# A pre-norm layer of causal attention and a 32-expert MoE on 8 cores: row list by one-hot products on TensorE, casts held until x is read, norm evictions one group later, values two steps behind exp

## The chip, the cores and the metric

One Trainium2 chip, 8 NeuronCores, one program on all of them. The four sequences are shared by pairs of cores: a core owns 2048 of the 4096 rows of its sequence (alternating tiles of 128 rows) and reads the other 2048 for keys and values. No data passes between cores. The metric is the device time of the slowest core in microseconds (us). TensorE is PE, VectorE is DVE, ScalarE is ACT, GpSimd is POOL and SyncE is SP.

## The reference, cut to what matters

```
n  = layernorm(x)                                   # x: [4, 4096, 1024], eps 1e-5
kv = (n @ w_kv_down) @ w_kv_up                      # rank 128, then k and v: 16 heads x 64
q  = n @ w_q
y  = softmax(causal(q k^T / 8)) v                   # per head
x  = x + y @ w_out
n  = layernorm(x)
out = x + shared(n) + sum over the 6 chosen of 32 experts of weight * expert(n)
      # expert and shared: (silu(n Wg) * (n Wu)) Wd; experts 512 wide, shared 1024 wide
      # chosen: top 6 of softmax(n @ router^T) + bias, weights normed over the 6
```

## The kernel before, in words

Every engine runs one fixed list of instructions; semaphores tie the lists together. Nothing is planned at run time, so the order of the lines is the order of the work on each engine, and a wait holds everything behind it on that engine. The stages, with what each engine does:

**1. Norm and latent (`att_dve`, `att_act`, `att_pe`).** DVE first fills constant rows of the key, query and value buffers (L347 to L355, ten memsets, semaphore `c_ones`). 32 tiles of x (128 rows, 512 KB each) come over SP's queue into 8 buffers; tile `it` is issued when tile `it-8` is normed (`pa_xn`). They are handled in 8 groups of four: DVE takes the statistics (L380), ACT the square root and then the normed bf16 tile (L325), PE transposes it (L231), DVE evicts the transpose (L368). In a group DVE waits for its own four transposes before it starts the statistics of the next. PE forms the rank-128 latent (L222), which DVE evicts two groups later (L374).

**2. Projections of head pair 0.** 24 tiles in the order of `_projection`: 8 of k (L245), then q, v, m, v four times (q L249 with 8 matmuls, m L255 a row that holds the softmax shift, v L259). They use two PSUM halves; `project` waits until the tile before last is evicted (`pj_ev`). All evictions are DVE's (`evict_projection`, L400), and a tile of k takes three instructions (L407 to L409).

**3. The attention loop.** 8 head pairs of 72 steps (`IPP`), 576 in all. In step g PE issues `scores(g+2)` (L273), `values(g-1)` (L290) and a part of the projections of the next head pair (`sub_at`); ACT does `exp(g)` (L337, L342) into one of four p buffers; DVE masks the diagonal steps (L444), evicts a finished unit (L451, L452), inverts the sums (L456) and evicts projections. `values(g-1)` waits for the mask of its step.

**4. Output projection, residual, second norm, router (`ffn_pe`, `ffn_dve`).** When step 504 of 576 is reached, SP issues 16 loads of x (L206, 8 MB) for the residual. PE projects tile t (L698), DVE adds x to it (L917, which waits for load t). Groups of four again: statistics, norm, transpose (L710), router product (L686).

**5. The shared expert and the routing table.** Four row blocks `tb`; in each, 8 times gate and up (`shared_gu`, L735 and L745), then down (L760). DVE computes the top 6, ranks and the table of 127 blocks of 128 rows between its own multiplications (L944) and additions (L951). `posu` is the place of each of the 2048x6 choices in a list of 127x128 places. **The row list:** POOL writes it to HBM with 96 scattered DMAs of 128 4-byte elements (`ids`, L1154), each 12th waiting for one before. In SP's list, ahead of the output rows of tile 12, SP waits for all of them, loads the list (`idl`) and an identity (`idfn`), and PE transposes it (L784) ahead of the last four down products. Gathered rows (`xl`) and weight slots are fetched by POOL after that: its list there goes in the order dispatch, slot 1 (after the rows of tiles 6 to 11 are stored), slot 2 (after the rows of tiles 12 to 15 are stored), slot 3, four `xl` gathers, slots 4 to 6.

**6. The block loop.** 127 blocks of 128 gathered rows through an expert (L835, L841, L814). **7. Combine:** each tile gathers its 6 rows and adds them (L1139).

**The casts.** The weights come as f32; POOL's queue casts them to bf16 in HBM: the shared ones in one DMA (L495), then 64 DMAs, gate-up (L506, 4 MB read) and down of each of the 32 experts, four in flight, each waiting for the one four before (`pre`). POOL starts on them when 20 tiles are normed (L494). SP waits for the last of them before it loads slot 0, and POOL before its first gather.

Of the kernel before, what the change touches and what calls it, by code (L numbers as in the profile page):

```python
# [20 lines left out]
I32 = mybir.dt.int32  # L21
# [35 lines left out]
IPP = 72  # L57


def _projection():  # L60
# [11 lines left out]
def build_nc():  # L72
# [7 lines left out]
    d_idf = nc.dram_tensor("identf", [128, 128], F32, kind="ExternalInput").ap()  # L80
# [9 lines left out]
    d_fill = nc.dram_tensor("idfill", [NBLK, 128], F32, kind="ExternalInput").ap()  # L90
# [5 lines left out]
    d_ids = nc.dram_tensor("ids", [NBLK * 128, 1], F32, kind="Internal").ap()  # L96
# [21 lines left out]
    pbuf = [at(f"p{i}", 65536 + 2048 * i, 1024, BF16) for i in range(4)]  # L118
    absq = at("absq", 106496, 512, BF16)
# [30 lines left out]

    c_id = sem("c_id")
    c_msk = sem("c_mask")
# [6 lines left out]
    fill_done = sem("fill_done")  # L159
# [49 lines left out]
    def att_pe():  # L209
# [28 lines left out]
        def project(p, k):  # L238
            n, kind, c, s, last = SUBS[k]
            out = pj[n % 2]  # L240
            seq = 24 * p + n
            if s == 0 and seq >= 2:
                TEN.wait_ge(pj_ev, seq - 1)
# [8 lines left out]
            elif kind == "m":  # L252
                TEN.wait_ge(k_mx, p + 1)
                TEN.wait_ge(pj_ev, seq - 1)
                ins = TEN.matmul(out[0:65, 0:512], kmx[:, 0:65], absq[:], start=True, stop=True)  # L255
# [8 lines left out]
        def scores(g):  # L264
            p, h, quarter, u, kind, j, first, last = ITS[g]
            if g % IPP == 0:
                TEN.wait_ge(pj_ev, 24 * (p + 1))
# [11 lines left out]
        def values(g):  # L279
            p, h, quarter, u, kind, j, first, last = ITS[g]  # L280
            if MASKED[kind]:
                TEN.wait_ge(d_msk, mcount[g])
            else:
                TEN.wait_ge(a_exp, g + 1)
            if first and u >= 2:
                TEN.wait_ge(d_o, u - 1)
            n = len(PIECES[kind])
            for m, (ks, dj, w, off) in enumerate(PIECES[kind]):
                col = (ks * 16 + j + dj) * 192 + h * 64
                ins = TEN.matmul(obank[u % 2][:, 512 - w:512], vb[p % 2][:, col:col + 128],  # L290
                                 pbuf[g % 4][:, off:off + w], start=(first and m == 0), stop=(last and m == n - 1))
# [5 lines left out]
        for k in range(NSUB):  # L297
            project(0, k)
        TEN.wait_ge(c_ones, 1)
        scores(0)  # L300
        scores(1)
        for g in range(NIT):
            if g + 2 < NIT:
                scores(g + 2)
            if g >= 1:
                values(g - 1)
# [3 lines left out]
        values(NIT - 1)  # L310
# [3 lines left out]
    def att_act():  # L314
# [14 lines left out]
        SCA.wait_ge(pa_tp, 32)  # L329
        for g in range(NIT):  # L330
            p, h, quarter, u, kind, j, first, last = ITS[g]
            SCA.wait_ge(s_done, g + 1)
            if g >= 4:
                SCA.wait_ge(v_av, g - 3)
            src = pbS[:, (g % 2) * 1024:(g % 2 + 1) * 1024]
            if kind == "diag1":
                SCA.activation(out=pbuf[g % 4][:].rearrange("p (s k) -> p s k", s=2)[:, :, 0:384],  # L337
                               in_=src.rearrange("p (s k) -> p s k", s=2)[:, :, 0:384],
                               func=AF.Exp).then_inc(a_exp, 1)
            else:  # L340
                w = 768 if kind == "diag2" else 1024
                SCA.activation(out=pbuf[g % 4][:, 0:w], in_=src[:, 0:w], func=AF.Exp).then_inc(a_exp, 1)  # L342

    def att_dve():
        VEC.memset(eps[:], 1e-5)
        VEC.memset(kmx[:], 0.0)
        for s in range(2):  # L347
            VEC.memset(kaug[s][1][0:64, :], 0.0)
# [960 lines left out]
```

## Time and profile before

| | before |
|---|---|
| runs (us) | 2547.69, 2492.16, 2492.82; median 2492.82 |
| profiled execution | 2499.5 us, span of core 7 (slowest) 2498.5; cores 2452.0 to 2498.5 |
| busy, share of span | PE 69%, DVE 48%, ACT 34%, POOL 24% |
| head pairs 0 to 7 on core 7 | first score product 343.0, x loads for the residual from 999.7, last exp 1072.7 |
| shared expert | first gate product 1209.8, last 1425.2 |
| block loop | first product 1508.4, last 2269.8 |
| combine | last addition 2494.5 |

Times inside the execution are counted from the start of the core's span, and all rows are of core 7 unless they say otherwise. A group of instructions has its count, its busy time or its durations, and what the engine waited for just ahead of it. "PE pbt L784 <- DMA idfn" is a wait of PE at line 784 that ended with that DMA. PEclk is the TensorE clock that was granted, as a share of full speed. The DMA share is the busy share of the core's 16 DMA engines; GB/s is what they moved.

### The profile page before, as it was taken

Reading aid. Unit: us, or ns where it says so; the run is one execution under the profiler, and the core shown is the slowest. Engines: PE = TensorE matmul, PEld = TensorE weight load, DVE = VectorE, ACT = ScalarE, POOL = GpSimd, SP = SyncE. Lnnn points to the kernel's source line nnn. Section 1 sums busy time; section 2 is a strip of 40 time slices with the busy share of each in tenths; the row PEclk is TensorE's granted clock in tenths of the full one; section 3 lists DMA queues with packets and bytes.
Section 4 is the critical chain, followed back from the end, with each engine's and each line's share of the span. In section 5 each row is a group of like instructions: output and inputs, shape, how many; then the busy total and the mean of one; then the engine's idle time right before and its main releaser. Section 6 shows DMA issues by size and latency. Waiting matters only on the chain.

```text
span 2498.5 us, 33759 instructions; the slowest of 8 cores (2452.0 to 2498.5 us)
## 1 busy us (share of the span) xinstructions
PE 1727.6 (69%) x9373; PEld 832.0 (33%) x9373; DVE 1194.6 (48%) x2194; ACT 843.9 (34%) x928; POOL 602.9 (24%) x646
## 2 busy tenths in 40 slices
PE   1400269789789789956778528999999999994000
PEld 1200024334334334323433214555555554552000
DVE  6510376876876876525662102333333333332556
ACT  1300028668668668822200002222222222221000
POOL 0000000000000000000043424454454444454542
PEclk9655569889889889978889868999999999997555
DMA  5899999999999999994099516888888888746997
GB/s 134 181 119 120 113 111 122 109 109 112 109 109 110 110 109 109 119 131 148 35 93 74 58 36 210 286 287 287 280 277 298 288 287 280 235 140 202 323 333 276
DMA packets 108039, 428.95 MB, mean 172 GB/s; under 512 B 42193, under 2 KB 42832, under 8 KB 96032
## 3 DMA queue, kind: packets, MB, share of 16 engines
q0 software_dynamic: 71984, 295.48, 64.2%
q1 hardware_dynamic: 35888, 131.31, 19.2%
q8 instruction: 97, 1.59, 0.3%
q14 instruction: 70, 0.57, 0.1%
HBM read 749.61 MB, written 194.89 MB: 378 GB/s over the span
## 4 chain that ended last, share of the span: by engine, by line
PE 49%; DMA 14%; DVE 14%; another core or an unknown queue 7%; issue 6%; ACT 4%; DVEq 4%; POOL 2%; ACTq 0%; POOLq 0%; SPq 0%
PE pbB L835 9%; PE pbB L841 9%; PE pbS L814 9%; DMA ids<-tab,posu 7%; PE pbS L273 6%; PE pbB L290 5%; DMA cb<-ys,posu 5%; ACT p L342 3%; PE pbt L794 2%; PE pbt L249 2%; DVE ls L456 2%; PE pbS L698 2%; POOL cb L1218 2%; DVE cb L1139 1%
## 5 line engine op out<-in xcount | busy, mean ns | idle before, releaser
L342 ACT ACTIVATE p<-pbS 128x1024 bf16<-128x1024 f32 (+1 forms) x512 | 494.1, 995 | 237.4 <-PE pbS L273 229.2
L290 PE MATMUL pbB<-p,v 128*128 128x512 bf16 (+3 forms) x1280 | 353.5, 369 | 62.8 <-DVE p L444 62.7
L273 PE MATMUL pbS<-q,k 65*128 65x512 bf16 (+7 forms) x1280 | 355.8, 370 | 5.6 <-ACT p L342 2.8
L885 ACT ACTIVATE ysb<-pbS,wsc 128x1024 f32<-128x1024 f32 x127 | 141.4, 1113 | 430.9 <-PE pbS L814 377.4
L1117 DVE TENSOR_TENSOR hmb<-pbB,hss 128x512 bf16<-128x512 f32 x127 | 87.9, 692 | 400.5 <-PE pbB L841 311.4
L835 PE MATMUL pbB<-wbytes,xT 128*128 x1016 | 241.4, 380 | 6.8 <-DVE xT L1109 2.1
L814 PE MATMUL pbS<-wbytes,hTb 128*128 x1016 | 240.0, 379 | 1.0 <-DVE hTb L1133 1.0
L841 PE MATMUL pbB<-wbytes,xT 128*128 x1016 | 240.0, 379 | 0.0
L1168 POOL DMA_INDIRECT wbytes<-wdn,idxw x126 | 124.5, 988 | 305.4 <-DVE wsc L1128 276.7
L231 PE MATMUL pbt<-idn,p 128*128 128x128 bf16 x256 | 26.5, 274 | 244.7 <-ACT p L325 243.6
L290 PEld LDWEIGHTS pbB<-p,v 128*128 128x128 bf16 x1280 | 123.7, 101 | 211.2 <-issue 112.0
L506 POOL DMA_DIRECT2D wgu<-wallg x32 | 16.0, 501 | 636.4 <-DMA wgu<-wallg 636.4
L1139 DVE TENSOR_TENSOR cb<-cb 128x1024 f32<-128x1024 f32 x96 | 117.6, 1225 | 103.6 <-DMA cb<-ys,posu 63.3
L273 PEld LDWEIGHTS pbS<-q,k 65*128 65x128 bf16 (+1 forms) x1280 | 117.0, 102 | 149.9 <-issue 104.7
L1154 POOL DMA_INDIRECT ids<-tab,posu x96 | 95.1, 991 | 296.2 <-DVEq L1051 192.9
L893 ACT ACTIVATE hss<-pbB 128x512 bf16<-128x512 f32 x127 | 75.8, 597 | 203.4 <-PE pbB L835 184.3
L1161 POOL DMA_INDIRECT wbytes<-wgu,idxw x126 | 124.8, 990 | 74.0 <-DMA yout<-xst 37.4
L841 PEld LDWEIGHTS pbB<-wbytes,xT 128*128 128x128 bf16 x1016 | 99.5, 98 | 120.2 <-issue 0.6
L1175 POOL DMA_INDIRECT xl<-xn,idsb x127 | 122.2, 963 | 49.6 <-issue 41.8
L835 PEld LDWEIGHTS pbB<-wbytes,xT 128*128 128x128 bf16 x1016 | 98.1, 97 | 102.7 <-issue 16.2
L1109 DVE COPY xT<-pbt 128x1024 bf16<-128x1024 bf16 x127 | 87.8, 691 | 81.4 <-PE pbt L794 68.2
L814 PEld LDWEIGHTS pbS<-wbytes,hTb 128*128 128x128 bf16 x1016 | 94.3, 98 | 91.2 <-issue 1.2
(161 smaller groups left out, 2089.0 us busy)
## 6 DMA issues: line engine op xcount, KB each, us to landing
wgu<-wallg POOLq DMA_DIRECT2D x32, 2048.0 KB, 58.3
ys<-ysb SPq DMA_DIRECT2D x127, 512.0 KB
wdn<-walld POOLq DMA_DIRECT2D x32, 1024.0 KB, 58.0
xstage<-xown SPq DMA_DIRECT2D x16, 512.0 KB, 8.0
xstage<-xoth SPq DMA_DIRECT2D x16, 512.0 KB, 12.2
xst<-xown SPq DMA_DIRECT2D x16, 512.0 KB, 101.0
yout<-xst SPq DMA_DIRECT2D x16, 512.0 KB, 2.7
cb<-yout SPq DMA_DIRECT2D x16, 512.0 KB, 11.2
```

What stands on the lines that cost most here:

```text
L273: ins = TEN.matmul(pbS[:, (g % 2) * 1024 + off:(g % 2) * 1024 + off + w], kaug[p % 2][h][0:rows, col:col + 128], qaug[p % 2][h][0:rows, (q ...
L290: ins = TEN.matmul(obank[u % 2][:, 512 - w:512], vb[p % 2][:, col:col + 128], pbuf[g % 4][:, off:off + w], start=(first and m == 0), stop= ...
L342: SCA.activation(out=pbuf[g % 4][:, 0:w], in_=src[:, 0:w], func=AF.Exp).then_inc(a_exp, 1)
L814: ins = TEN.matmul(pbS[:, y0 + n * 512:y0 + (n + 1) * 512], hTb[:, (i % 2) * 512 + c * 128:(i % 2) * 512 + (c + 1) * 128], w_cols(i, 2 * ( ...
L835: ins = TEN.matmul(pbB[:, 0:512], xT[:, xt0 + cc * 128:xt0 + (cc + 1) * 128], w_cols(i, 2 * cc * 1024), start=(cc == 0), stop=(cc == 7))
L841: ins = TEN.matmul(pbB[:, 512:1024], xT[:, xt0 + cc * 128:xt0 + (cc + 1) * 128], w_cols(i, 2 * (cc * 1024 + 512)), start=(cc == 0), stop=( ...
L885: SCA.activation(out=ysb[:, (i % 2) * 1024:(i % 2 + 1) * 1024], in_=pbS[:, (i % 2) * 1024:(i % 2 + 1) * 1024], func=AF.Copy, scale=wsc[:, ...
L1139: ins = VEC.tensor_tensor(out=cb[:, b0:b0 + 1024], in0=cb[:, b0:b0 + 1024], in1=cb[:, b0 + (k + 1) * 1024:b0 + (k + 2) * 1024], op=ALU.add)
L1154: GPS.indirect_dma_start(out=d_ids[:, :], out_offset=bass.IndirectOffsetOnAxis(ap=posu[:, t * 6 + k:t * 6 + k + 1], axis=0), in_=tab[:, 18 ...
L1161: GPS.indirect_dma_start(out=wsl[:, s * WROW:s * WROW + 8192], out_offset=None, in_=d_wgu[:, :], in_offset=bass.IndirectOffsetOnAxis(ap=id ...
L1168: GPS.indirect_dma_start(out=wsl[:, s * WROW + 8192:(s + 1) * WROW], out_offset=None, in_=d_wdn[:, :], in_offset=bass.IndirectOffsetOnAxis ...
L1175: GPS.indirect_dma_start(out=xlf[:, b * ROWP // 2:(b * ROWP + ROW) // 2], out_offset=None, in_=d_xn[:, :], in_offset=bass.IndirectOffsetOn ...
```

## The change

- **Casts**: POOL starts the cast DMAs when 26 tiles are normed, not 20. SP waits for expert 0 alone (`cast_wait`) ahead of slot 0, and each gather of block j for the experts 0 to j.
- **Constant rows**: the ten memsets move from DVE to POOL, behind its three first loads and ahead of the `wq` load.
- **Norm**: DVE evicts the transposes of a group after the statistics of the next (`evict_xT` of 4b-4 to 4b-1 in group b), and the latents three groups later, not two.
- **Projections**: the order is now k, q0, q1, m0, q2, m1, q3, m2, m3 and then all of v, for every head pair; |q| has two buffers. For head pair 0 ACT evicts half of each k and q and all of v (`evict_first`, semaphore `pj_act`), and the first two score products go ahead of v.
- **Values**: `values(g-2)` in step g, not `values(g-1)`, with five p buffers (`LAG`, `NP`); DVE's handling of finished units moves by one step as well.
- **Row list**: the fill of the list, the 96 scattered DMAs, the loads of list and identity and the transpose are gone. DVE splits `posu` into block and lane, and for each of the 96 columns of choices it makes two 128x128 f32 one-hot matrices, one scaled by the row number; PE multiplies them and adds them up in PSUM (96 f32 matmuls, 127 columns). Five of them stand behind each `shared_gu(j)` from j = 12 to 30, the last behind j = 31. DVE makes them behind `shared_mul(j)`, in four buffers.

```diff
     tiles = [("k", c) for c in range(8)]
-    for c in range(4):
-        tiles += [("q", c), ("v", 2 * c), ("m", c), ("v", 2 * c + 1)]
+    tiles += [("q", 0), ("q", 1), ("m", 0), ("q", 2), ("m", 1), ("q", 3), ("m", 2), ("m", 3)]
+    tiles += [("v", c) for c in range(8)]
...
             if g + 2 < NIT:
                 scores(g + 2)
-            if g >= 1:
-                values(g - 1)
+            if g >= LAG:
+                values(g - LAG)
...
+        for n in range(16):
+            evict_first(n)
+        SCA.wait_ge(c_ones, 1)
+        for n in range(16, 24):
+            evict_first(n)
...
-            if b >= 2:
-                evict_lat(b - 2)
+            if b >= 3:
+                evict_lat(b - 3)
...
-            for it in range(4 * b, 4 * b + 4):
-                evict_xT(it)
-        evict_lat(6)
-        evict_lat(7)
+            if b >= 1:
+                for it in range(4 * b - 4, 4 * b):
+                    evict_xT(it)
+        for it in range(28, 32):
+            evict_xT(it)
+        for b in range(5, 8):
+            evict_lat(b)
...
+        for s in range(2):
+            GPS.memset(kaug[s][1][0:64, :], 0.0)
+            GPS.memset(qaug[s][1][0:64, :], 0.0)
+            GPS.drain()
+            GPS.memset(kaug[s][0][64:65, :], 1.0)
+            GPS.drain()
+            GPS.memset(vb[s][:].rearrange("p (t c) -> p t c", c=192)[:, :, 64:128], 1.0)
+        GPS.drain()
+        for s in range(2):
+            GPS.memset(kaug[s][1][0:1, :], 1.0)
+        GPS.drain().then_inc(c_ones, 1)
         GPS.wait_ge(pa_xn, 8)
...
-        GPS.wait_ge(pa_xn, 20)
+        GPS.wait_ge(pa_xn, 26)
...
+    def cast_wait(eng, e):
+        for q in range(4):
+            if 2 * e + 1 >= q:
+                eng.wait_ge(pre[q], 16 * ((2 * e + 1 - q) // 4 + 1))
+
+    def list_part(j):
+        return range(max(5 * (j - 12), 0), max(min(5 * (j - 11), 96), 0))
...
-            if t == 12:
-                for q in range(12):
-                    SYN.wait_ge(disp[q], 16 * 8)
-                SYN.dma_start(out=idl[0:NBLK, :], in_=d_ids.rearrange("(b p) o -> b (p o)", p=128)).then_inc(id_in, 16)
-                SYN.dma_start(out=idfn[:], in_=d_idf[:, :]).then_inc(id_in, 16)
...
-                for q in range(4):
-                    SYN.wait_ge(pre[q], 16 * 16)
+                cast_wait(SYN, 0)
...
+        def list_mm(j):
+            for n in list_part(j):
+                TEN.wait_ge(r_oh, n + 1)
+                TEN.matmul(pbt[:, 0:256].bitcast(F32)[:, 0:NBLK], ohl[n % 4][:], ohb[n % 4][:, 0:NBLK],
+                           start=(n == 0), stop=(n == 95)).then_inc(r_acc, 1)
...
                 shared_gu(tb * 8 + hc)
+                list_mm(tb * 8 + hc)
...
-                TEN.wait_ge(id_in, 32)
-                TEN.transpose(pbt[:, 0:256].bitcast(F32)[:, 0:NBLK], idl[0:NBLK, :],
-                              idfn[0:NBLK, 0:NBLK]).then_inc(r_idT, 1)
...
+        def list_rows(j):
+            for n in list_part(j):
+                if n >= 4:
+                    VEC.wait_ge(r_acc, n - 3)
+                VEC.tensor_scalar(out=ohl[n % 4][:], in0=tab[:, 208:336], scalar1=lanf[:, n:n + 1],
+                                  scalar2=tab[:, 185 + n // 6:186 + n // 6], op0=ALU.is_equal, op1=ALU.mult)
+                VEC.tensor_scalar(out=ohb[n % 4][:], in0=tab[:, 208:336], scalar1=blkf[:, n:n + 1],
+                                  scalar2=None, op0=ALU.is_equal).then_inc(r_oh, 1)
...
                 shared_mul(tb * 8 + hc)
+                list_rows(tb * 8 + hc)
...
-        for t in range(16):
-            for k in range(6):
-                n = t * 6 + k
-                if n >= 12:
-                    GPS.wait_ge(disp[n % 12], 16 * (n // 12))
-                GPS.indirect_dma_start(
-                    out=d_ids[:, :],
-                    out_offset=bass.IndirectOffsetOnAxis(ap=posu[:, t * 6 + k:t * 6 + k + 1], axis=0),
-                    in_=tab[:, 185 + t:186 + t], in_offset=None).then_inc(disp[n % 12], 16)
...
             s = j % NSLOT
+            if j < 32:
+                cast_wait(GPS, j)
```

## Rows read from the trace of the kernel before

**Rows 1.** The page, the span in 40 slices (62.5 us each): GB/s moved by DMA

```profile
GB/s 134 181 119 120 113 111 122 109 109 112 109 109 110 110 109 109 119 131 148 35 93 74 58 36 210 286 287 287 280 277 298 288 287 280 235 140 202 323 333 276
```

**Rows 2.** Chain of waits that ended last, a piece of the list stretch: start, us, what

```profile
1265.75 27.04 DMA ids<-tab,posu
```

**Rows 3.** Line 506, the casts: durations ns min/median/max, first and last issue us

```profile
L506 POOL DMA_DIRECT2D wgu<-wallg x32: 498/498/524, 106.9 to 1055.3; - x32
L506 POOL DMA_DIRECT2D wdn<-walld x32: 497/497/522, 107.4 to 1065.9; - x32
```

**Rows 4.** Stretches near the casts' end: busy by engine, PEclk, DMA share, GB/s

```profile
1110.00:1114.00 4.00, 0.00 (x0) 0.00 (x0) 0.94 (x1) 0.00 (x0) 0.00 (x0) 0.50 0.71 83
...
1122.00:1126.00 4.00, 0.00 (x0) 0.00 (x0) 0.75 (x1) 0.00 (x0) 0.00 (x0) 0.59 0.97 317
```

**Rows 5.** Waits: engine, line, released by: us in total, times, longest

```profile
DVE ast L380 <- DMA xstage<-xoth: 129.8, 4, 34.2
```

**Rows 6.** Line 206, residual loads of x: all; then landing of the first nine

```profile
L206 SPq DMA_DIRECT2D xst<-xown x16: 328/894/44501, 999.7 to 1125.3; - x16
...
DMA to landing us min/median/max: 41.4/124.6/127.2
```

**Rows 7.** Timeline of DVE at the residual: start, us, operation [idle before, releaser]

```profile
1113.06 1.23 DVE L917 TENSOR_TENSOR xst<-pbS,xst 128x1024 f32<-128x1024 f32 x1 [27.53 <-DMA xst<-xown]
...
1166.92 1.23 DVE L917 TENSOR_TENSOR xst<-pbS,xst 128x1024 f32<-128x1024 f32 x1 [2.23 <-PE pbS L698]
...
1191.31 1.23 DVE L917 TENSOR_TENSOR xst<-pbS,xst 128x1024 f32<-128x1024 f32 x1 [2.23 <-PE pbS L698]
```

**Rows 8.** Timeline, first gate product of the shared expert

```profile
1209.82 1.89 PE L735 MATMUL pbS<-yT,wsh 128*128 128x512 bf16 x8
```

**Rows 9.** Core 3: lines 206 and 735, first and last start

```profile
L206 SPq DMA_DIRECT2D xst<-xown x16: 328/873/61008, 984.0 to 1121.9; - x16
...
L735 PE MATMUL pbS<-yT,wsh x256: 376/379/631, 1206.9 to 1386.6; 128*128 128x512 bf16 x128
```

**Rows 10.** Timeline of DVE in the first norm: statistics of groups 0, 4 and 5

```profile
36.20 4.84 DVE L380 BATCH_NORM_STATS2 ast<-xstage 128x6 f32<-128x512 f32 x8 [0.19 <-issue]
...
94.50 4.83 DVE L380 BATCH_NORM_STATS2 ast<-xstage 128x6 f32<-128x512 f32 x8
...
110.46 4.83 DVE L380 BATCH_NORM_STATS2 ast<-xstage 128x6 f32<-128x512 f32 x8
```

**Rows 11.** Stretches of one head pair: busy PE, PEld, DVE, ACT, POOL, then as rows 4

```profile
627.00:659.00 32.00, 20.35 (x87) 8.66 (x86) 30.51 (x52) 14.95 (x17) 0.99 (x2) 0.79 1.01 110
659.00:721.00 62.00, 57.30 (x311) 26.68 (x310) 39.08 (x77) 52.61 (x57) 1.99 (x4) 1.00 0.99 108
```

**Rows 12.** Timeline of the shared expert: down, block 1's start, up and gate, last addition

```profile
1254.92 1.89 PE L760 MATMUL pbB<-wsh,smidn 128*128 128x512 bf16 x8 [1.43 <-DVE xst L951]
...
1270.28 3.19 PE L735 MATMUL pbS<-yT,wsh 128*128 128x512 bf16 x8
...
1395.63 1.89 PE L745 MATMUL pbS<-yT,wsh 128*128 128x512 bf16 x8
...
1397.36 1.89 PE L735 MATMUL pbS<-yT,wsh 128*128 128x512 bf16 x8
...
1493.54 0.69 DVE L951 TENSOR_TENSOR xst<-pbB,xst 128x512 f32<-128x512 f32 x1 [1.03 <-PE pbB L760]
```

**Rows 13.** Waits of PE between 1207 and 1510

```profile
PE pbt L784 <- DMA idfn<-identf: 49.6, 1, 49.6
PE pbB L760 <- issue: 18.8, 3, 12.0
```

**Rows 14.** Small f32 work: line 1082 (busy us, mean ns), line 784 (weights, product)

```profile
L1082 DVE SCALAR_TENSOR_TENSOR slotf<-rel3f,tab 128x127 f32<-128x127 f32 x4 | 0.9, 282 | 0.0
...
L784 PEld LDWEIGHTS pbt<-idfn,idl x1: 182/182/182, 1477.6 to 1477.6; 127*128 127x128 f32 x1
L784 PE MATMUL pbt<-idfn,idl x1: 446/446/446, 1477.6 to 1477.6; 127*128 127x127 f32 x1
```

More of the change, by code:

```diff
@@ L149, in build_nc, with evicted, act_evicted @@
         sub_at[1 + (k * 64) // NSUB].append(k)
+    def evicted(p, n):
+        if n < 0:
+            p, n = p - 1, n + 24
+        return min(n + 1, 16) if p == 0 else 16 + 24 * (p - 1) + n + 1
+    def act_evicted(n):
+        return sum(1 for kind, c in PT[:n + 1] if kind != "m")
     c_id = sem("c_id")
+    pj_act = sem("pj_act")
     c_msk = sem("c_mask")
@@ L284, in values @@
                 TEN.wait_ge(a_exp, g + 1)
+            if g % IPP == 0:
+                TEN.wait_ge(pj_ev, evicted(p, 23))
+                if p == 0:
+                    TEN.wait_ge(pj_act, act_evicted(23))
             if first and u >= 2:
@@ L290, in values @@
                 ins = TEN.matmul(obank[u % 2][:, 512 - w:512], vb[p % 2][:, col:col + 128],
-                                 pbuf[g % 4][:, off:off + w], start=(first and m == 0), stop=(last and m == n - 1))
+                                 pbuf[g % NP][:, off:off + w], start=(first and m == 0), stop=(last and m == n - 1))
             ins.then_inc(v_av, 1)
@@ L296, in att_pe @@
         TEN.wait_ge(w_q, 16)
-        for k in range(NSUB):
+        first_v = NSUB - 8
+        for k in range(first_v):
             project(0, k)
@@ L301, in att_pe @@
         scores(1)
+        for k in range(first_v, NSUB):
+            project(0, k)
         for g in range(NIT):
@@ L309, in att_pe @@
                     project(g // IPP + 1, k)
-        values(NIT - 1)
+        for g in range(NIT - LAG, NIT):
+            values(g)
         TEN.wait_ge(w_out, 16)
@@ L432, in evict_projection @@
                 VEC.tensor_copy(dst, src[:, 0:512].rearrange("p (t a d) -> p t a d", t=4, a=2)).then_inc(pj_ev, 1)
-        for n in range(24):
+        for n in range(16):
             evict_projection(0, n)
@@ L466, in att_dve @@
         VEC.wait_ge(c_msk, 16)
-        for g in range(NIT + 8):
+        for g in range(NIT + 9):
             if g < NIT:
                 mask(g)
-            if g - 1 >= 0 and (g - 1) in ends:
-                evict_unit(ends.index(g - 1), g - 1)
+            if g >= LAG and (g - LAG) in ends:
+                evict_unit(ends.index(g - LAG), g - LAG)
             for b in range(32):
-                e = ends[2 * b + 1]
-                if 2 <= g - e <= 5:
-                    invert(b % 2, g - e - 2)
-                if g - e == 6:
+                e = ends[2 * b + 1] + LAG
+                if 1 <= g - e <= 4:
+                    invert(b % 2, g - e - 1)
+                if g - e == 5:
                     finish(b)
@@ L563, in build_nc @@
     slott = at("slott", C0 + 5344, 128, I32)
-    idl = at("idl", C0 + 7392, 128, F32)
-    idfn = at("idfn", C0 + 7904, 128, F32)
+    ohl = [at(f"ohl{i}", C0 + 6368 + 1024 * i, 128, F32) for i in range(4)]
+    ohb = [at(f"ohb{i}", C0 + 6880 + 1024 * i, 128, F32) for i in range(4)]
+    blki = at("blki", 68608, 96, I32)
+    lani = at("lani", 69120, 96, I32)
+    blkf = at("blkf", C0 + 10880, 96, F32)
+    lanf = at("lanf", C0 + 11296, 96, F32)
     idsb = at("idsb", C0 + 5856, 128, U32)
@@ L594, in build_nc @@
     x1_out = [sem(f"x1_out{g}") for g in range(3)]
-    disp = [sem(f"disp{q}") for q in range(12)]
+    r_oh = sem("r_oh")
+    r_acc = sem("r_acc")
     slot_in = sem("slot_in")
@@ L1181, in slot_gather @@
             dn_gather(j)
-        for q in range(4):
-            GPS.wait_ge(pre[q], 16 * 16)
         GPS.wait_ge(r_tab, 1)
```

97 lines of the change are left out of this document (57 added, 40 removed).

## The prediction

> **What bounds the kernel now.** I read the span in slices first. From the second slice to the eighteenth DMA moves a flat 109 to 134 GB/s after the first reads of x at 181, then comes a hole (35 to 93), then 280 and more in the block loop [rows 1]. The flat stretch is the casts: they are issued from 106.9 to 1065.9 us [rows 3]. The reader is to see two things in what other transfers do beside them. In the first norm a tile of x that waits behind the casts takes up to 34 us, four of them 130 us together [rows 5]. At the residual it is the same: of the loads issued at 999.7 the first lands after 41 us, the third after 113 (DVE goes on at 1113.1), which is about 35 us for each 512 KB tile [rows 6, 7]. When the casts end, the rate goes from 83 to 317 GB/s [rows 4] and the other twelve tiles are no obstacle any more. I put the moment from which loads flow at 1122.
>
> So the first half has two tracks: the engines (norm, attention) and the casts, and they meet at the residual. Core 3 shows which one decides: it reaches the residual loads at 984.0, 15.7 us ahead of core 7, and its shared expert starts at 1206.9, only 2.9 us ahead [rows 6, 8, 9]. Attention is not what sets the start of the shared expert; the casts are. The second half is one track: the shared expert with the row list (in the chain of waits a piece of 27 us for the scattered DMAs, and five more like it [rows 2]), the block loop, the combine.
>
> **The casts' end.** In the old kernel casts took from 106.9 to 1122, that is 1015 us, and x waiting beside them did not slow them as far as the flat rate tells [rows 1], so I keep 1015. The new start is tile 26 normed. DVE's first statistics are at 36.2 [rows 10], behind ten memsets; without them they start when x lands, about 9. A group takes 16.0 us (94.5 to 110.5 [rows 10]); with the evictions of the last group ready, DVE keeps 5.4 of statistics, 0.7 latent, 1 for the root, and about 3.8 for four evictions of which two wait for PE: 11. Six groups after a first one that is complete at 15, plus two tiles: 84. Reading 26 tiles and three weight loads, 16.4 MB at 181 GB/s [rows 1], takes 91. I take 87. The casts then end at 87 + 1015 = 1102, 20 us earlier. "Later" in tiles is earlier in time. Bounds: 80 and 100.
>
> **Norm, projections, attention** (how early the engines reach the residual). The waits for x go: 136 with one of 5.9. The memsets give 27, the shorter groups some 30. Head pair 0's projections lose a third of DVE's work on k and q and hide v's evictions on ACT: 9. Values two steps behind remove PE's waits for masks, but of a head pair's 94 us the first 32 are full of DVE work (30.5 of 32 busy, PE 20.4) and in the other 62 PE is busy 57.3 [rows 11]; the same instructions remain, so I take 1 to 2 us for each head pair, 12 in all (bounds 0 and 40). v at the end of a head pair's projections makes steps there lighter and those with q heavier: nothing, at most 5 lost. Together about 210 us. This is not a gain: it moves the residual loads from 999.7 to 790 and the end of attention from about 1084 to 874, still under the casts. Tiles land at 831 and every 35 us after it, the eighth at 1076; the ninth comes with the casts' end at 1102.
>
> **From there to the shared expert.** The first two groups of four are done under the casts. The third is added tile by tile, 3.5 us each, until 1114; the fourth 24.4 us later (1166.9 to 1191.3 [rows 7]); the first gate product 18.5 us behind the last addition (1191.3 to 1209.8 [rows 7, 8]): 1157, against 1209.8. **Gain 53 us.** Of 210 us that the engines win, 157 are spent waiting for tiles of x; what is left is 20 us of earlier casts and 33 us of work that used to follow the casts and now lies beside them. The three loads of shared weights (6 MB) stand behind x in SP's queue as before, and flow with it.
>
> At this place the Trainium skill (DMA: Bandwidth & Descriptors, "Queues, rings and completion order") has a rule that speaks for more: each DMA engine takes the queues that have work in turn, packet by packet. Taken as an even split it is the third rival below; the rows above show about one part in eight for x (15 of some 120 GB/s).
>
> **The shared expert and the row list.** The old stretch from the first gate product to the last addition is 1494.2 - 1209.8 = 284 us [rows 8, 12]. A group of eight products takes 1.73 [rows 12], a row block 24 of them, 41.5, four 166; row block 0 takes 60.5 (1209.8 to 1270.3), 19 more for routing, and the table adds about 7 in block 1. So 192 without the list; the other 92 are the wait for the identity, 49.6 [rows 13], and holes of PE that nothing in the trace releases, 18.8 at the down products among them [rows 13], all inside the dispatch. I take them as its cost and as gone.
>
> The new list: PE may not start gate j+1 before its list products of j, and these wait for DVE, which makes the one-hots only behind the multiplication of j, which waits for PE's up of j. Nothing overlaps. From the issue of up: the multiplication ends after 2.6 us (1.9 for the products, 0.7 on DVE), then five pairs of DVE instructions at 0.20 each by line 1082 (four in 0.9 [rows 14]), 2.1, then the last product with weights, 0.2 to 0.6: 5.2, where the next gate came after 1.73. That is 3.5 us, 19.2 times: 67. PE idles 1.4 us in each, so I add 10 for stretches at the lower clock (the granted clock is 0.79 where PE is busy 20 of 32 us, 1.00 in the other stretch [rows 11]). Bounds: 45 if DVE takes half as long, 119 in the rival. So 192 + 77 = 269: **gain 15.** The four small conversions ahead of `r_pos` (1 us) fall beside down products.
>
> The product itself is priced by the f32 transpose, 0.45 us behind 0.18 of weights [rows 14]. DVE needs 0.41 a row, so PE can just keep up. The Trainium skill (FP8 and Floating Point Precision, "TensorE Precision Notes") says that a true f32 product passes four times through the array; if the transpose is one pass and the product four, the pace would be PE's, the gain of 15 would be lost and the time by it would be 2440.
>
> **The rest.** After the last addition nothing moves: POOL's gathers of slots 2 and 3 and of the first rows still stand behind the stores of tiles 12 to 15, so block 0 comes 14 us after it as now. In SP's list the wait at tile 12 is gone, which frees nothing that someone waits for. In POOL's list the memsets delay `wq`, needed at 115, and not `wkvd`; `cast_wait` finds all casts done, as the first gather comes two row blocks behind 1157. Block loop and combine stay. Sum against the profiled execution: 2499.5 - 53 - 15 = 2431.5; that execution is 6.7 above the median of the three runs, so 2425.
>
> **Rivals.**
> 1. *The list costs more than the dispatch gave.* For it: the chain PE, DVE, PE above, and a clock that falls where PE waits. PE at 0.63 a row makes 4.5 us a group, and a gate that starts at half clock 1.7 more: 6.2 x 19.2 = 119. Then 311 instead of 284, in all 2499.5 - 53 + 27, less 6.7: 2467. Against it: after 1.4 us of idle time at row block 0's down products eight products still take 1.9 us, full speed [rows 12]. Chance 0.20.
> 2. *The last tiles of x still fall behind the casts.* Tile 31 is issued at about 81, 6 us ahead of them. Four tiles at 34 us put attention 136 later; then four residual tiles land under the casts, all four groups follow them but one, and the shared expert starts 80 after 1102. 2456, less 6.7: 2450. Chance 0.12.
> 3. *x gets an even share beside the casts* (55 GB/s, 9.5 us a tile). Then the residual never waits, the shared expert starts 87 us after attention, at 961: 249 + 15 gained, 2229. Against it: both stretches where such loads were seen. Chance 0.03.
> 4. *Slower: POOL's memsets hold the casts.* They stand in POOL's list ahead of everything, and DVE took 27.8 us for them. No row shows POOL at such work. Each us beyond 87 delays the casts' end by one. At 3 times DVE's time nothing happens; at 5.6 times (155 us) the change is worth nothing; at 8 times (226) the time is 2564. Chance 0.05.
>
> **The numbers.** The forecast has 0.60 and by its bounds runs from 2390 to 2458: casts' start -7 to +13, list -22 to +15. With rivals 1 and 2 the range is 2380 to 2480. A change of this kernel can be told from none at 2%, that is below 2443. Of the forecast three quarters and a little lie there, with parts of 1 and 2 and all of 3: faster 0.62, same 0.34, slower 0.04.
>
> **What would show it.** Statistics of x without a wait over 6 us, last of them near 90; casts issued from about 87 and 20 us earlier at the end; first residual load issued near 790 but DVE waiting for x at line 917 for over 100 us in sum; the shared expert at 1157; 5.2 us from one up to the next gate from j = 12 on, with clock near 1; no hole over 5 us in PE there. I am wrong if residual tiles come faster than one in 30 us under the casts, if the casts' length changes by over 20 us, or if a list product takes over 0.6 us.

## The result, and where the time went

Before 2510.13 us median (2492.16 to 2547.69, 4 runs), after 2433.36 (2424.54 to 2536.31, 4 runs). The ratio is 0.9751 with a 95% interval of 0.9702 to 0.9799: faster by 2.5%. Ratios leave out executions in which one die ran at a lower clock; the medians here and below hold all of them. The profiled execution of the changed kernel took 2433.44 us; its slowest core is now core 1 (span 2432.1, the others 2399.3 to 2430.5).

The page of the changed kernel, TensorE's granted clock and the bytes moved in 40 slices of 60.8 us:

```profile
PEclk8789889889889975658999989999999999997555
GB/s 231 174 109 113 111 111 123 110 109 112 110 112 108 121 123 119 119 141 124 108 54 42 26 130 254 299 275 303 294 286 253 292 292 288 189 134 220 324 323 285
```

The flat stretch of the casts [rows 1] is still there; it starts with the third slice and ends in the eighteenth. The reader is to see how little has changed in it, though the engines' work inside has moved by over 200 us. The lines of the casts, of the statistics and of the residual loads on core 1 (durations, then first and last issue; they answer to [rows 3, 10, 6]):

```profile
L561 POOL DMA_DIRECT2D wgu<-wallg x32: 498/498/522, 86.4 to 1021.4; - x32
L561 POOL DMA_DIRECT2D wdn<-walld x32: 497/497/524, 86.9 to 1030.8; - x32
```

```profile
L416 DVE BATCH_NORM_STATS2 ast<-xstage x64: 674/676/696, 7.1 to 90.7; 128x6 f32<-128x512 f32 x64
```

```profile
L213 SPq DMA_DIRECT2D xst<-xown x16: 327/1130/89129, 789.0 to 1014.5; - x16
...
DMA to landing us min/median/max: 41.6/190.9/296.1
```

Statistics end at 90.7, where they ended at 280.3 on core 7 before. The residual loads are issued at 789.0 and not at 999.7. And then DVE waits for them, as the timeline of its line 980 shows (the same operation as in [rows 7]; the wait ahead of it stands in the brackets):

```profile
899.76 1.23 DVE L980 TENSOR_TENSOR xst<-pbS,xst 128x1024 f32<-128x1024 f32 x1 [27.20 <-DMA xst<-xown]
...
966.18 1.23 DVE L980 TENSOR_TENSOR xst<-pbS,xst 128x1024 f32<-128x1024 f32 x1 [27.18 <-DMA xst<-xown]
999.66 1.23 DVE L980 TENSOR_TENSOR xst<-pbS,xst 128x1024 f32<-128x1024 f32 x1 [32.26 <-DMA xst<-xown]
1032.03 1.22 DVE L980 TENSOR_TENSOR xst<-pbS,xst 128x1024 f32<-128x1024 f32 x1 [31.14 <-DMA xst<-xown]
1066.49 1.23 DVE L980 TENSOR_TENSOR xst<-pbS,xst 128x1024 f32<-128x1024 f32 x1 [33.24 <-DMA xst<-xown]
1090.23 1.23 DVE L980 TENSOR_TENSOR xst<-pbS,xst 128x1024 f32<-128x1024 f32 x1 [12.27 <-DMA xst<-xown]
```

One tile every 32 to 35 us, until the casts end: the rate (last column of the stretches, GB/s) then doubles within 4 us, as in [rows 4], where it rose between 1114 and 1122.

```profile
1082.00:1086.00 4.00, 2.28 (x11) 0.84 (x9) 0.00 (x0) 0.72 (x1) 0.00 (x0) 1.00 0.53 119
1086.00:1090.00 4.00, 0.00 (x0) 0.00 (x0) 0.00 (x0) 0.00 (x0) 0.00 (x0) 0.72 0.92 246
```

The first gate product comes at 1143.7. The sum from there, slowest core against slowest core and mean of the eight against mean (times of the first gate product; the other rows are lengths, "block loop" from the first to the last multiplication of DVE in it):

| us | core 7 before | core 1 after | difference | mean before | mean after | difference |
|---|---|---|---|---|---|---|
| first gate product | 1209.8 | 1143.7 | -66.1 | 1208.2 | 1148.4 | -59.8 |
| to the last addition of the shared expert | 283.7 | 270.0 | -13.7 | 267.6 | 270.7 | +3.1 |
| to the first block's multiplication | 20.3 | 26.2 | +5.9 | 21.9 | 23.5 | +1.6 |
| block loop | 758.3 | 766.7 | +8.4 | 746.4 | 747.1 | +0.7 |
| to the last addition of the combine | 222.4 | 221.5 | -0.9 | 222.3 | 221.3 | -1.0 |
| sum | | | -66.4 | | | -55.4 |

Two things can be read in it. All of the gain of an average core lies ahead of the shared expert. And the row list gained only where the old one was slow; in the mean of the eight cores it cost 3 us.

The step of the new list, from the timeline of PE on core 1 (L805 up, L814 list products, L826 down, L795 gate):

```profile
1249.84 1.24 PE L805 MATMUL pbS<-yT,wsh 128*128 128x512 bf16 x5
1252.83 2.27 PE L814 MATMUL pbt<-ohb,ohl 128*128 128x127 f32 x10 [1.75 <-DVE ohb L1129]
1254.93 15.66 PE L826 MATMUL pbB<-wsh,smidn 128*128 128x512 bf16 x64
```

and its two lines of DVE with PE's, from 1140 to 1420 (busy us, mean ns | idle before):

```profile
L814 PE MATMUL pbt<-ohb,ohl 128*128 128x127 f32 x192 | 43.7, 314 | 28.4 <-DVE ohb L1129 28.2
L1127 DVE TENSOR_SCALAR ohl<-tab,lanf 128x128 f32<-128x128 f32 x96 | 32.5, 338 | 0.0
...
L1129 DVE TENSOR_SCALAR ohb<-tab,blkf 128x128 f32<-128x128 f32 x96 | 26.9, 280 | 0.0
```

PE waits 28.2 us for the first one-hot pair of a step, 20 times, and then goes at DVE's pace: five rows in 2.27 us, 0.45 each. The 96 products are 192 instructions. From one gate to the next such a step takes 7.11 us, a bare one 3.45. The 64 down products follow in 15.66 us without a hole.

### The profile page after: what moved, and what is told of

Read it like the earlier page. It is cut to its first block, busy times and chain, and to the rows that moved or that the text cites. A ratio compares the mean times of both kernels' runs of the same rounds, so it can differ in the third digit from the quotient of the medians.

```text
span 2432.1 us, 34509 instructions; the slowest of 8 cores (2399.3 to 2432.1 us)
## 1 busy us (share of the span) xinstructions
PE 1766.5 (73%) x9564; PEld 859.5 (35%) x9564; DVE 1195.1 (49%) x2360; ACT 854.4 (35%) x948; POOL 535.2 (22%) x559
## 4 chain that ended last, share of the span: by engine, by line
PE 56%; DVE 14%; another core or an unknown queue 10%; DMA 8%; issue 5%; DVEq 3%; POOL 2%; ACT 1%; SPq 0%; ACTq 0%; POOLq 0%
PE pbB L898 9%; PE pbB L904 9%; PE pbS L877 8%; PE pbS L286 7%; PE pbB L307 7%; DMA cb<-ys,posu 5%; PE pbt L857 2%; DVE ls L501 2%; PE pbS L795 2%; PE pbS L805 2%; PE pbt L260 2%; PE pbt L814 2%; POOL cb L1286 2%; PE pbS L758 1%
## 5 line engine op out<-in xcount | busy, mean ns | idle before, releaser
L948 ACT ACTIVATE ysb<-pbS,wsc 128x1024 f32<-128x1024 f32 x127 | 141.5, 1114 | 432.4 <-PE pbS L877 377.8
L758 PE MATMUL pbS<-wout_sb,yT 128*128 128x512 bf16 x256 | 70.3, 442 | 112.7 <-DVE xst L980 112.7
L898 PEld LDWEIGHTS pbB<-wbytes,xT 128*128 128x128 bf16 x1016 | 98.3, 98 | 110.2 <-issue 26.2
L980 DVE TENSOR_TENSOR xst<-pbS,xst 128x1024 f32<-128x1024 f32 x16 | 19.4, 1220 | 210.2 <-DMA xst<-xown 194.4
```

The source lines that it names most:

```text
L758: ins = TEN.matmul(pbS[:, (t % 2) * 1024 + n * 512:(t % 2) * 1024 + (n + 1) * 512], yT[:, p * 2048 + t * 128:p * 2048 + (t + 1) * 128], wo ...
L898: ins = TEN.matmul(pbB[:, 0:512], xT[:, xt0 + cc * 128:xt0 + (cc + 1) * 128], w_cols(i, 2 * cc * 1024), start=(cc == 0), stop=(cc == 7))
L948: SCA.activation(out=ysb[:, (i % 2) * 1024:(i % 2 + 1) * 1024], in_=pbS[:, (i % 2) * 1024:(i % 2 + 1) * 1024], func=AF.Copy, scale=wsc[:, ...
```

## The experiments

My theory after the result: the start of the shared expert is set by the casts' end and the tiles of x that land beside the casts; attention and the list set little. The rivals: the list was worth its forecast, the hold of the casts did it all, or attention's gain counted directly. All eight cores of each run were read; the means:

| run | ratio (95%) | casts, last gate-up issue | residual loads issued | first gate product | to last addition | block loop |
|---|---|---|---|---|---|---|
| before | 1 | 1051.9 | 997.4 | 1208.2 | 267.6 | 746.4 |
| after | 0.9751 (0.9702, 0.9799) | 1026.0 | 790.7 | 1148.4 | 270.7 | 747.1 |
| new_all_but_list | 0.9817 (0.976, 0.9874) | 1025.8 | 790.8 | 1148.8 | 260.8 | 745.7 |
| old_with_new_list | 1.005 (0.9995, 1.0104) | 1051.2 | 994.4 | 1208.9 | 277.4 | 746.6 |
| old_hold_26 | 1.0087 (0.9933, 1.024) | 1070.7 | 862.7 | 1208.0 | 266.9 | 749.2 |
| new_hold_20 | 1.0019 (0.9926, 1.0112) | 1017.2 | 938.4 | 1169.2 | 270.8 | 760.3 |
| residual_in_cast_queue | not given | 1059.9 | 790.9 | 967.6 | 271.7 | 755.8 |
| residual_values_one_step | 0.8998 (0.8904, 0.9093) | 1061.0 | 786.7 | 964.7 | 272.6 | 748.6 |
| list_one_step_later | 0.9548 (0.9442, 0.9655) | 1023.7 | 790.3 | 1146.7 | 220.9 | 750.0 |
| residual_and_list | 0.8834 (0.8755, 0.8913) | 1059.9 | 790.8 | 967.6 | 223.5 | 756.7 |
| residual_on_two_queues | 0.9634 (0.9455, 0.9814) | 1030.8 | 790.1 | 1128.5 | 272.0 | 752.9 |
| two_casts_in_flight | 0.9751 (0.9591, 0.9911) | 1051.9 | 789.7 | 1145.5 | 270.8 | 747.3 |
| old_residual_in_cast_queue | 0.9805 (0.9606, 1.0004) | 1071.0 | 999.6 | 1174.6 | 253.1 | 748.0 |

**new_all_but_list**: the changed kernel with the old fill, 96 scattered DMAs, loads and transpose.

```diff
-                list_mm(tb * 8 + hc)
...
+                TEN.wait_ge(id_in, 32)
+                TEN.transpose(pbt[:, 0:256].bitcast(F32)[:, 0:NBLK], idl[0:NBLK, :],
+                              idfn[0:NBLK, 0:NBLK]).then_inc(r_idT, 1)
```

> The changed kernel with the old row list (scattered DMAs, list and identity loads, transpose) put back; all else changed. Theory (the gain is where the casts end and what lies beside them; the new list is worth 14 us): shared expert starts at 1144 as in the changed kernel, from there to the last addition 284 us as before instead of 271, about 2447 us, ratio to before 0.98. Rival (the gain is the dispatch that is gone): shared expert starts at 1144, but the holes grow again or were the real cost, over 2470, ratio 0.99 or more.

Measured 2445.16 us (2437.73 to 2453.09). The waits of PE for the old list, on core 1 and then on core 7:

```profile
PE pbt L851 <- DMA idfn<-identf: 53.1, 1, 53.1
```

```profile
PE pbt L851 <- DMA idfn<-identf: 81.2, 1, 81.2
```

On cores 0 to 3 the old list makes the shared expert 250 to 253 us long, on cores 4 and 5 256 and 264, on cores 6 and 7 it makes it 281; the new one takes 270 to 273 on every core. So the new list loses some 20 us where the old was quick and wins 10 where it was slow, and the metric, the slowest core, sees the 10 (12 in the medians, with intervals that overlap). In the mean of the cores the new list is 10 us the longer one in this kernel (270.7 against 260.8).

**old_with_new_list**: the kernel before with the new list only: one-hot rows of DVE and products of PE for dispatch, loads and transpose.

> The kernel before with the new row list alone. Theory: shared expert starts at 1210 as before, 271 us to the last addition instead of 284; slowest core 10 to 20 us faster, ratio 0.994. Cores that lost less to the dispatch gain nothing. Rival (the list is the gain): about 2430 to 2440, ratio 0.975.

Measured 2535.74 us (2500.09 to 2685.36). The new list alone is worth nothing here and may cost: on the mean core the shared expert takes 277.4 us against 267.6. The expected 0.994 was too good, because I had priced the old list from core 7 alone. It takes longer here than in the changed kernel (272 to 285 by core against 270 to 273), and the granted clock goes with it. PE's waits for one-hots are 27.9 us on cores 0 and 3 alike (28.2 on core 1 of the changed kernel). But the first 60 us of the shared expert have a granted clock of 0.76 to 0.78 on cores 2 to 5, the ones that take 280 to 285, and of 0.90 to 0.91 on the other four, which take 272 to 274. Eight products are 2.10 us from start to start on core 3 (first pair of lines, granted clock 0.78 there) and 1.73 on core 0 (second pair, 1.00):

```profile
1220.55 2.28 PE L746 MATMUL pbS<-yT,wsh 128*128 128x512 bf16 x8
1222.65 2.27 PE L736 MATMUL pbS<-yT,wsh 128*128 128x512 bf16 x8
```

```profile
1209.65 1.89 PE L746 MATMUL pbS<-yT,wsh 128*128 128x512 bf16 x8
1211.37 1.89 PE L736 MATMUL pbS<-yT,wsh 128*128 128x512 bf16 x8
```

Some 60 us at that pace cost about 10 us. Why the clock was lower on those four cores in this execution is open.

**old_hold_26**: the kernel before, its casts held as in the changed one.

```diff
-        GPS.wait_ge(pa_xn, 20)
+        GPS.wait_ge(pa_xn, 26)
```

> The kernel before with one number changed: casts start at 26 tiles normed instead of 20. Theory: casts start near 134 and end near 1137 to 1150; the waits for x in the first norm (136 us) go, attention ends 130 us earlier, and DVE waits for residual tiles for over 100 us instead; shared expert at 1190 to 1205 instead of 1210, ratio 0.992 to 1.0. Rival (attention sets the end, so the removed waits come out): 136 us faster, ratio 0.945.

Measured 2552.7 us (2497.13 to 2673.47), a ratio whose interval holds 1. The stages show it better. Statistics end at 145 and not at 280, the residual loads are issued 135 us earlier, the casts begin 29 us later, and the first gate product comes at 1208.0 against 1208.2. DVE's waits for x at the residual on core 7, 38.5 us before, take the 135 us up:

```profile
DVE xst L917 <- DMA xst<-xown: 181.8, 6, 34.5
```

The hold gives attention time and takes it from the casts. Alone it is worth nothing.

**new_hold_20**: the changed kernel with 26 put back to 20.

> The changed kernel with casts from 20 tiles normed, as before. Theory: casts start near 62 and end near 1062; at least four tiles of x fall behind them, attention ends 130 us later (about 1000), four residual tiles land under the casts; shared expert at 1140 to 1155, the time within 1% of the changed kernel. Rival (holding the casts is what gives the gain): 130 us slower than the changed kernel, about 2560.

Measured 2498.11 us (2478.41 to 2508.14): the expectation, within 1% of the changed kernel, missed. The casts start at 65 in place of 88, but their last gate-up is issued only 9 us earlier (1017.2 against 1026.0). And tiles of x now wait beside them in the norm, here on core 4:

```profile
DVE ast L416 <- DMA xstage<-xoth: 126.2, 6, 33.4
DVE ast L416 <- DMA xstage<-xown: 80.0, 6, 38.9
DVE xst L980 <- DMA xst<-xown: 20.9, 2, 20.6
```

The waits in the norm are 206 us there, so the residual loads go out at 977 and attention ends at 1059: tiles of x have no time left to land under the casts, and the four groups of the residual run behind the casts. First gate product 1169.7, 21 us later. That is rival 2 of the prediction, brought about by this edit. The block loop of this run was 13 us longer in the mean (769 and 791 on cores 7 and 5); no edit touches it, and this part of the 65 us between the medians stays unexplained.

**residual_in_cast_queue**: the changed kernel, its 16 residual loads and 3 loads of shared weights moved out of SP's list into POOL's queue, between the casts.

```diff
-        SYN.wait_ge(pj_done, 24 * 8)
-        SYN.wait_ge(s_done, IPP * 7)
-        for t in range(16):
-            SYN.dma_start(out=xst[:, t * 1024:(t + 1) * 1024], ...
+            if n == 46:
+                GPS.wait_ge(pj_done, 24 * 8)
+                GPS.wait_ge(s_done, IPP * 7)
+                for t in range(16):
+                    GPS.dma_start(out=xst[:, t * 1024:(t + 1) * 1024], ...
+            if n == 50:      # shared weights 0 and 1; 2 ahead of n == 53
```

> The changed kernel with the 16 residual loads of x and the three loads of shared weights taken out of SP's list and put into POOL's, between the casts of experts 22 to 26 (ahead of casts 46, 50 and 53), so that they share the casts' queue instead of running beside it. Theory (the residual waits because a load beside the casts gets one tile in 35 us): tiles land within 60 to 100 us of their issue at 789, DVE's wait for them falls from 194 us to under 30, shared expert at 960 to 985 instead of 1144, casts end later, at about 1150, and nothing waits for them: 2250 to 2290 us. Rival (the casts' end bounds the time whatever the order): shared expert early but the gathers wait for the casts, which end later; 2420 or more.

The two executions that a ratio would keep took 2251.76 and 2283.45 us, against 2433 for the changed kernel; the other four took 2430.69 to 2515.98, so that the median of the six is 2442.83. The stretch from 790 to 870 on core 1, first of the changed kernel, then of this one:

```profile
790.00:870.00 80.00, 75.34 (x359) 30.14 (x358) 43.06 (x81) 67.61 (x73) 2.00 (x5) 0.98 0.99 120
```

```profile
790.00:870.00 80.00, 76.51 (x367) 30.85 (x366) 41.89 (x81) 69.48 (x76) 10.35 (x20) 0.98 0.99 179
```

179 GB/s for 120, at the same busy share of 0.99. In the casts' own queue a tile lands 33 to 52 us after its issue, all 16 before DVE asks for the first at 872 (core 1):

```profile
DMA to landing us min/median/max: 33.4/41.4/51.6
```

DVE's line of the residual waits for no tile. The first gate product comes at 967.6, **181 us** earlier. The casts' last issue is 34 us later and is hidden. This is what the earlier attention was worth; in the changed kernel it was lost to tiles of x.

**residual_values_one_step**: the same with `LAG = 1`, values one step behind exp as before.

> residual_in_cast_queue with values one step behind exp again (LAG 1). Theory: attention is now on the path, so what the two steps give shows in the time: 5 to 12 us slower than residual_in_cast_queue. Rival (two steps give nothing, DVE's work sets these stretches): within 2 us of it.

Measured 2255.26 us (2244.26 to 2485.41). Waits of PE from 130 to 870 on core 7, with two steps and then with one:

```profile
PE pbt L251 <- DVE kmxp L446: 37.1, 22, 2.9
PE pbB L302 <- DVE p L484: 27.1, 32, 1.8
PE pbt L255 <- DVE kmxp L446: 11.6, 7, 1.7
```

```profile
PE pbB L302 <- DVE p L484: 66.9, 55, 3.3
PE pbt L251 <- DVE kmxp L446: 13.1, 7, 2.6
```

The wait for masks falls by 40 us, and the wait of the k and q projections for the eviction ahead of them rises by 36: DVE is the late engine in both, only another customer of it stands in line. From the first exp of the full-width line to the last it is 720.7 us with two steps and 716.8 with one. Two steps give nothing; if anything they cost 2 to 4 us, and the expected loss of 5 to 12 from undoing them missed.

**list_one_step_later**: four rows behind each step from j = 8, and PE's products of j only behind gate and up of j+1.

```diff
-        return range(max(5 * (j - 12), 0), max(min(5 * (j - 11), 96), 0))
+        return range(max(4 * (j - 8), 0), max(min(4 * (j - 7), 96), 0))
...
-                list_mm(tb * 8 + hc)
+                list_mm(tb * 8 + hc - 1)
+                if tb * 8 + hc == 31:
+                    list_mm(31)
```

> The changed kernel with four list rows a step from j = 8 on instead of five from j = 12, and PE's list products of j put behind gate and up of j+1, so that DVE makes the one-hots under them. Theory (3.66 us a step, of which 1.4 is PE waiting for DVE and 2.27 the products): 24 steps of 1.8 us, 44 instead of 70 us, last addition 25 to 30 us earlier, about 2406 us. Rival (DVE's pace sets it): no change.

Measured 2394.47 us (2379.77 to 2445.58). The same stretch of PE as above:

```profile
1250.38 1.89 PE L805 MATMUL pbS<-yT,wsh 128*128 128x512 bf16 x8
1252.10 1.05 PE L814 MATMUL pbt<-ohb,ohl 128*128 128x127 f32 x8
1252.99 3.62 PE L826 MATMUL pbB<-wsh,smidn 128*128 128x512 bf16 x16
```

No wait for DVE, and four rows in 0.89 us from start to start: **0.22 us a row**, not 0.45. From the first gate to the last addition it is 220.9 us instead of 270.7. So 50 of the list's 79 us over the 192 of the bare expert (the prediction's sum) were PE held by DVE's one-hots: 28 us of waits for the first of a step, and 22 (96 rows at 0.45 less 0.22) in which PE went at DVE's pace. The expected 25 to 30 us counted the waits alone.

**residual_and_list**: the two together.

> Both of the last two edits in one kernel. Theory: they add up, as they lie on different stretches of one path: 27 us below residual_in_cast_queue, 2225 to 2265 us. Rival: the earlier last addition is lost to gathers behind the casts.

Measured 2215.09 us (2200.13 to 2244.27), ratio 0.8834 to the kernel before (0.8755 to 0.8913): better than both kernels by far, and their gains add (first gate 967.6, then 223.5). The profile is of the slowest execution, 2244.27 us, in which core 3 had a block loop of 803 us.

**residual_on_two_queues**: the changed kernel, tiles 1, 3, 5 and 7 of the residual issued from ACT's list at step 504.

```diff
+            if g == IPP * 7:
+                SCA.wait_ge(pj_done, 24 * 8)
+                for t in (1, 3, 5, 7):
+                    SCA.dma_start(out=xst[:, t * 1024:(t + 1) * 1024], ...
```

> The changed kernel, but tiles 1, 3, 5 and 7 of the residual loads are issued from ACT's list at step 504, so that two queues hold tiles of x beside the casts. In the changed kernel one tile lands every 33 to 35 us there (194 us of waits at DVE's line of the residual, 8 of them). Theory (each queue with work gets its turn, so two queues get two turns): tiles land in pairs every 35 us, the first eight are in by about 930 where it was 1082, the ninth to twelfth come at 35 us each still under the casts, the waits for x fall to about 150 us in fewer tiles, and only the last four tiles follow the casts: first gate product of the shared expert near 1130, against 1144 to 1154. Rival (x has a fixed share of the rate, however many queues hold it): tiles still one in 33 to 35 us, first gate product 1144 to 1154. ACT loses some 4 us for the four issues.

Measured 2419.73 us (2410.52 to 2428.95). DVE's timeline on core 1, where x2 means two tiles back to back:

```profile
907.40 2.36 DVE L985 TENSOR_TENSOR xst<-pbS,xst 128x1024 f32<-128x1024 f32 x2 [14.64 <-DMA xst<-xown]
942.28 2.35 DVE L985 TENSOR_TENSOR xst<-pbS,xst 128x1024 f32<-128x1024 f32 x2 [32.53 <-DMA xst<-xown]
975.24 1.22 DVE L985 TENSOR_TENSOR xst<-pbS,xst 128x1024 f32<-128x1024 f32 x1 [20.36 <-DMA xst<-xown]
1010.07 1.22 DVE L985 TENSOR_TENSOR xst<-pbS,xst 128x1024 f32<-128x1024 f32 x1 [33.61 <-DMA xst<-xown]
```

Two tiles in 35 us while both queues hold some, one in 33 to 35 us when only SP's does. First gate product 1128.5, expected 1130. The share of x goes by queues.

**two_casts_in_flight**: the changed kernel, each cast waiting for the one two before it.

```diff
-            if n >= 4:
-                GPS.wait_ge(pre[n % 4], 16 * (n // 4))
+            if n >= 2:
+                GPS.wait_ge(pre[(n - 2) % 4], 16 * ((n - 2) // 4 + 1))
```

> The changed kernel, but each cast waits for the one two before it and not four before it: at most two casts are queued. Theory A (the share of x goes by how much of the casts' work is queued beside it): a tile of the residual lands in 17 to 25 us instead of 33 to 35, the first eight by about 980, and the first gate product is 5 to 15 us earlier unless the casts take longer. Theory B (it goes by turns of the queues, and two casts still fill the engines): tiles one in 33 to 35 us, casts issued from 86 to about 1022 as now, first gate product 1144 to 1154. Rival: two in flight leave the DMA engines idle between casts, the casts take longer than 1000 us and all that follows moves by that.

Measured 2449.01 us (2446.74 to 2451.27). Tiles of x still come one in 29 to 36 us and the first gate product stays (1145.5). How much cast work stands queued does not matter to x. The issues run to 1052 instead of 1026, as theory B had not said, because each is now issued later against the one before; the rate doubles between 1086 and 1094, at most some 4 us later than in the changed kernel.

**old_residual_in_cast_queue**: the kernel before, residual loads in POOL's list ahead of cast 59, shared weights ahead of cast 62 and behind the last.

> The kernel before, with its 16 residual loads in POOL's list ahead of cast 59 and the shared-weight loads ahead of cast 62 and behind the last cast. My theory is that the old kernel has two tracks of nearly the same length: its attention ends at about 1084, its casts at about 1100. Then taking the wait for x away gives little there: no wait at DVE's line of the residual, last of its additions near 1163 and the first gate product at about 1180 to 1185 instead of 1204 to 1212, that is 20 to 30 us, ratio 0.988 to 0.992; while the same edit gave 170 us in the changed kernel, whose attention ends at 874. Rival (the wait for x alone is worth what it was in the changed kernel): ratio 0.95 or lower. Casts' last issue moves from 1055 to about 1105 and nobody waits for it.

Measured 2467.94 us (2450.0 to 2598.14), an interval that just reaches 1. First gate product 1174.6, 34 us earlier, where the same edit gave 181 in the changed kernel. Casts' last issue moved by 19 us, not by the expected 50. The gain at the gate was a little under-estimated (20 to 30), and the ratio of 0.9805 holds 14 us more that the theory does not name: the stretch to the last addition, with the old list in it, took 253.1 us for 267.6, down to 228 on core 5. The edit changes no line of the list, and why it was quicker is open. The theory stands: in the old kernel attention and casts end nearly together, and taking away one bound shows the other.

## Why the prediction was right, and where not

The forecast of 2425 was 8 us off, and its main step was right: attention would be ready 210 us earlier (measured 213, the first DVE addition at 870.3 against the forecast 874), and nearly all of it would be spent waiting for tiles of x that land one in 35 us. The experiments showed it: without that wait the same kernel is 181 us shorter up to the shared expert. That the sum came so close was luck in part: on the slowest cores the first gate product moved by 13 us more than forecast, and 13 of them were lost again behind the last addition, where nothing was forecast. The bounds of the forecast are also not quite those of its terms: -29 and +28 about 2425 are 2396 to 2453, not 2390 to 2458. By its steps:

- **Start of the casts: right.** Statistics from 7.1 (said 9), a group in 9.2 and 10.1 us (11), casts at 86.4 (87). Rival 4 did not occur: POOL fills the constant rows as fast as DVE, 3.5 us for each of the long rows on both.
- **Length of the casts: mis-sized.** The step "I keep 1015" took core 7's length for a constant. From the first cast to the last gate-up issue it is 945 us in the mean before and 938 after; on the cores of the two sums 948.4 and 935.0. The rate doubled at 1086 and not at 1102, and these 16 us are what moved the first gate product from the forecast 1157 to 1143.7 (a gain of 66 for 53; in the mean 60). What sets the length I did not isolate. It is 952 in new_hold_20, which starts its casts 23 us earlier and issues the last only 9 earlier, and 936 in old_hold_26. So that casts which start 20 us earlier also end 20 us earlier is not borne out by the runs, in either direction.
- **Attention: mis-sized, at no cost here.** "1 to 2 us for each head pair, 12 in all" for values two steps behind: the run with one step shows -2 to -4. Exp runs from 139.0 to 859.8 on core 1, 720.8 us against 726.3 on the same core before; part of the 5.5 may be v of head pair 0, which now lies behind the first exps; no run separates it. The rest of the 210 came from the norm, as said.
- **Residual: right.** 789.0 (790), one tile in 32 to 35 us (35), eight waits, 194.4 us in sum (over 100).
- **The row list: right for the slowest core, wrong as a general price.** 284 to 270 was foreseen as 269. But the term is a difference to the dispatch of one core. In the mean the old stretch took 268, and the new list lost 3. Inside the step, 3.66 us for each (3.5), 70 in all; the 10 us for a lower clock did not occur, after 1.4 us of idle time PE's next eight products still take 1.89. So 192 and 70 make 262, and the 270.0 measured hold 8 us that no term names: the total came out by a second exchange of errors. Rival 1's pace of 0.63 a row did not occur either: PE's own pace is 0.22.
- **"Block loop and combine stay": true in the mean (+0.7), not for the slowest core.** Which core runs a loop of 756 to 803 us and which one of 738 changes from run to run: cores 5 and 7 before, cores 1 and 3 after, most of all core 3 in the runs with the residual moved. In the slow ones a block takes 6.0 to 6.4 us for 5.86, with DMA's busy share over the loop at 0.75 to 0.80 for 0.81 to 0.83. With 6 us more ahead of the first block it took 14 us back here. Its cause was not tried.
- **Rival 3 (an even share for x) did not occur**, and residual_in_cast_queue reached its time, 2229 forecast against 2252, in another way.

## What to carry to other kernels

When two tracks meet at a point, price what each would give alone: 135 us of earlier attention and 29 us of later casts came to 0 in the old kernel. A load that hides beside a bulk transfer on another queue got that queue's share here, whatever its urgency; put it into the bulk transfer's own queue at the right place (181 us here for a few moved lines). And a producer and a consumer in one step of a loop serialise; one step between them was worth 50 us.

## What the runs showed of the hardware

- One queue of plain loads beside the casts moved a 512 KB tile in 33 to 35 us, 15 of 120 GB/s; two queues moved two tiles in the same time; halving the casts in flight changed nothing. By the Trainium skill (DMA: Bandwidth & Descriptors, "Queues, rings and completion order") each DMA engine goes round the queues that have work, packet by packet; the two-queue run agrees, with 35 us for a pair. Why the queue of x gets only about a seventh of what the casts' queue gets is open.
- An f32 product of 127 columns takes 0.22 us when nothing holds it, and stands as two instructions; eight bf16 products of 512 columns take 1.73, which is 0.22 for 512 columns. So f32 cost four times as much a column here. The Trainium skill (FP8 and Floating Point Precision, "TensorE Precision Notes") speaks of four passes for true f32, and the trace agrees with 0.22 us.
- The 96 scattered DMAs and the loads behind them kept PE waiting 53 us on core 1 and 81 on core 7, in one and the same execution (new_all_but_list); with the list made on the chip the shared expert took 270 to 273 us on every core.
- In one execution (old_with_new_list) the granted clock at the start of the shared expert was 1.00 on core 0 and 0.78 on core 3; eight products took 1.73 and 2.10 us, and with PE's waits for one-hots the same 27.9 us, the stretch took 272 and 285 us.
